# Loading and splitting the projection weight, and loading the first tiles of cross-attention, in the stage before it

## The diff under test

Folding's `wk`, `sq` and `bo` move into a tile `early` that shares its memory with the new `wo_parts`, the room of the split projection weight. After the products that read `wv` are made, folding loads `Wo` into `wv`'s room; ScalarE rounds it after the last of the folded products, and VectorE splits it after the copy of `sqT`. After the last `wkx` product, which is the last reader of `wqT`, folding loads token tiles 0 and 1 of `x` and `a_sc` and the bias into that room, which is where cross-attention keeps them. The semaphores of these loads live through both stages. Cross-attention drops its own loads, its own split and its waits for them.

```diff
+def rooms_in(spare):
+    room = spare.rearrange("p m t -> p (m t)")
+    wob, xin, aT = room[:, 0:D], room[:, 2 * D:(2 + NT) * D], room[:, (2 + NT) * D:(4 + NT) * D]
+    return wob, xin.rearrange("p (s n) -> p s n", n=D), aT.rearrange("p (s g q) -> p s g q", g=HG, q=P)
+
+def load_token_tile(eng, xin, aT, x, a_sc, tile_loaded, aT_loaded, blk, j):
+    eng.dma_start(xin[:, j, :], x.rearrange("b (t p) d -> (b t) p d", p=P)[blk * NT + j]).then_inc(tile_loaded[j], 16)
+    eng.dma_start(aT[:, j % 2, :, :], a_sc[blk, :, :, j * P:(j + 1) * P].rearrange("g p t -> p g t")
+                  ).then_inc(aT_loaded[j % 2], 16)
...
 def fold_weights(...):
-        wk = sb("W_wk", [P, KC, XH * XDH], F32)
+        wk = early[:, 0:KC * XH * XDH].rearrange("p (k n) -> p k n", k=KC)
         wv = sb("W_wv", [P, KC, XH * XDH], F32)
-        sq = sb("W_sq", [NS, D], F32)
-        bo = sb("W_bo", [1, D], F32)
+        sq, bo = early[0:NS, 6 * D:7 * D], early[0:1, 7 * D:8 * D]
+        wo_hi, wo_lo = wo_parts[:, 0:HG * D], wo_parts[:, HG * D:]
+        wo_given = wv[:, :, :].rearrange("p k n -> p (k n)")[:, 0:HG * D]
+        wob, xin, aT = rooms_in(spare[:, MS:, :])
...
+            sp.wait_ge(made, nth[("vT", len(GROUPS) - 1)] + 1)
+            sp.dma_start(wo_given.rearrange("p (g n) -> p g n", n=D), Wo.rearrange("(g p) n -> p g n", p=P)).then_inc(wo_given_loaded, 16)
+            sp.wait_ge(made, nth[("wkx", KD - 1, len(GROUPS) - 1)] + 1)
+            load_token_tile(sp, xin, aT, x, a_sc, tile_loaded, aT_loaded, 0, 0)
+            sp.dma_start(wob, Wo_b.partition_broadcast(P)).then_inc(bias_loaded, 16)
+            load_token_tile(sp, xin, aT, x, a_sc, tile_loaded, aT_loaded, 0, 1)
...
             take("sqT", sqT[:, :, :], bank[nth["sqT"] % 8][:, 0:KD * NS].rearrange("p (k s) -> p k s", k=KD))
+            dve.wait_ge(wo_rounded, 1)
+            nc.vector.tensor_tensor(wo_lo, wo_given, wo_hi.bitcast(F32), ALU.subtract).then_inc(wo_split, 1)
...
+            act.wait_ge(wo_given_loaded, 16)
+            nc.scalar.activation(wo_hi, wo_given, ACT.Copy).then_inc(wo_rounded, 1)
             for m in range(KD):
                 take(("dwkT", m), dwkT[:, m, :])
...
 def cross_attention(...):
-            load_at(0, 0)
-            sp.dma_start(wo[:, :, :], Wo.rearrange("(g p) n -> p g n", p=P)).then_inc(weights_loaded, 16)
-            sp.dma_start(wob[:, :], Wo_b.partition_broadcast(P)).then_inc(weights_loaded, 16)
-            load_at(0, 1)
...
-            pool.wait_ge(weights_loaded, WAIT_W)
+            pool.wait_ge(bias_loaded, 16)
...
-                    split_wo()
                     split_outputs(0, 0)
...
-                    act.wait_ge(weights_loaded, WAIT_W)
-                    nc.scalar.activation(wo_hi[:, :, :], wo[:, :, :], ACT.Copy).then_inc(wo_rounded, 1)
                     round_outputs(0, 16, 0)
...
-            pe.wait_ge(weights_loaded, WAIT_W)
...
-                        pe.wait_ge(wo_split, 1)
...
 def decoder_layer(nc, names, args):
+            with nc.sbuf_tensor("early", [P, 2 * HG * D], F32) as early:
+                pass
+            wo_parts = folded.enter_context(nc.sbuf_tensor("wo_parts", [P, 2 * HG * D], F32R))
+            bias_loaded = nc.alloc_semaphore("bias_loaded")
+            token_tile_loaded = [nc.alloc_semaphore(f"token_tile_loaded{s}") for s in range(NT)]
+            aT_loaded = [nc.alloc_semaphore(f"aT_loaded{s}") for s in range(2)]
```

More of the change, by code:

```diff
@@ L844 @@
 assert KEYS > P and TAIL >= 0
+def rooms_in(spare):
[6 more added lines that the diff above has]
+                  ).then_inc(aT_loaded[j % 2], 16)
 def fold_weights(nc, sem, spare, ctx768, Wq, Wk, Wv, Wout, bout, slot_query, d_Wq, d_Wk, d_bq, d_bk,
-                 wkx_hi, wkx_lo, vwo_hi, vwo_lo, dqk, dqb):
+                 wkx_hi, wkx_lo, vwo_hi, vwo_lo, dqk, dqb, early, wo_parts, x, a_sc, Wo, Wo_b, bias_loaded, tile_loaded, aT_loaded):
     with ExitStack() as ctx:
@@ L894, in fold_weights @@
         bd_zero = sem("W_bd_zero")
+        wo_given_loaded = sem("W_wo_given_loaded")
+        wo_rounded = sem("W_wo_rounded")
+        wo_split = sem("W_wo_split")
         block = ctx.enter_context(nc.Block())
@@ L1113, in upto, with cross_attention @@
     return min(value, most) if isinstance(value, int) else value
-def cross_attention(nc, sem, x, a_sc, Wo, Wo_b, wkx_hi, wkx_lo, vwo_hi, vwo_lo, dqk, small, spare, x2_sc, xn_sc, xT_sc, s_sc):
-    xv = x.rearrange("b (t p) d -> (b t) p d", p=P)
+def cross_attention(nc, sem, x, a_sc, wo_parts, bias_loaded, tile_loaded, aT_loaded, wkx_hi, wkx_lo, vwo_hi, vwo_lo, dqk, small, spare, x2_sc, xn_sc, xT_sc, s_sc):
     with ExitStack() as ctx:
@@ L1128, in cross_attention @@
         ident = sb("C_ident", [P, P], F32)
-        wo_hi = sb("C_wo_hi", [P, HG, D], F32R)
-        wo_lo = sb("C_wo_lo", [P, HG, D], F32R)
+        wo_hi, wo_lo = (wo_parts[:, r * HG * D:(r + 1) * HG * D].rearrange("p (g n) -> p g n", n=D) for r in range(2))
         aT_hi = sb("C_aT_hi", [P, HG, P], F32R)
@@ L1135, in cross_attention @@
         take = lambda n, size: room[:, n * D:n * D + size]
-        wob = take(0, D)
+        wob, xin, aT = rooms_in(spare)
         xn2 = take(1, D)
-        xin = take(2, NT * D).rearrange("p (s n) -> p s n", n=D)
-        aT = take(6, 2 * HG * P).rearrange("p (s g q) -> p s g q", g=HG, q=P)
         x2 = take(8, 2 * D).rearrange("p (s n) -> p s n", n=D)
@@ L1153, in cross_attention @@
         probT_lo = sb("C_probT_lo", [P, 2, XT, P], F32R)
-        wo = prob[:, :, :, :].rearrange("p s h c -> p (s h c)")[:, 0:HG * D].rearrange("p (g n) -> p g n", n=D)
         pA = ps("C_pA", [P, BLK], F32)
@@ L1165, in cross_attention @@
         ident_ready = sem("C_ident_ready")
[L1166 to L1170, removed]
         aT_rounded = sem("C_aT_rounded")
@@ L1202, in cross_attention @@
         NP = len(TP)
-        WAIT_W = 16 * 2
         def turned_prob(j, g):
@@ L1211, in load_at @@
             def load_at(i, j):
[L1213 to L1216, removed]
-            load_at(0, 0)
-            sp.dma_start(wo[:, :, :], Wo.rearrange("(g p) n -> p g n", p=P)).then_inc(weights_loaded, 16)
-            sp.dma_start(wob[:, :], Wo_b.partition_broadcast(P)).then_inc(weights_loaded, 16)
-            load_at(0, 1)
+                load_token_tile(sp, xin, aT, x, a_sc, tile_loaded, aT_loaded, i % NBLK, j)
             def tick(i, j, valid):
@@ L1307, in probT_low @@
                                         probT_hi[:, j % 2, at, :].bitcast(F32), ALU.subtract).then_inc(probT_lo_ready, 1)
-            def split_wo():
-                dve.wait_ge(wo_rounded, 1)
-                nc.vector.tensor_tensor(wo_lo[:, :, :], wo[:, :, :], wo_hi[:, :, :].bitcast(F32), ALU.subtract).then_inc(wo_split, 1)
             def split_outputs(t, j):
@@ L1470, in tick @@
                     at_least(pe, x1_ready, a)
-                    if isinstance(n, int) and n == 0:
-                        pe.wait_ge(wo_split, 1)
                     at_least(pe, slot_taken, upto(a - LAG_D, TILES))
@@ L2297, in decoder_layer @@
                      for name, shape in (("wkx_hi", [P, KD, XK]), ("wkx_lo", [P, KD, XK]), ("vwo_hi", [P, XT, D]), ("vwo_lo", [P, XT, D]))]
+            with nc.sbuf_tensor("early", [P, 2 * HG * D], F32) as early:
[4 more added lines that the diff above has]
+            aT_loaded = [nc.alloc_semaphore(f"aT_loaded{s}") for s in range(2)]
             phase(fold_weights, qc, a["ctx_768"], xattn("Wq"), xattn("Wk"), xattn("Wv"), xattn("Wout"), xattn("bout"), ffn("slot_query"),
-                         ffn("d_Wq"), ffn("d_Wk"), ffn("d_bq"), ffn("d_bk"), *split, dqk, dqb)
-            phase(cross_attention, a["x"], a_sc, attn("Wo_w"), attn("Wo_b"), *split, dqk, small, spare,
+                         ffn("d_Wq"), ffn("d_Wk"), ffn("d_bq"), ffn("d_bk"), *split, dqk, dqb,
+                         early, wo_parts, a["x"], a_sc, attn("Wo_w"), attn("Wo_b"), bias_loaded, token_tile_loaded, aT_loaded)
+            phase(cross_attention, a["x"], a_sc, wo_parts, bias_loaded, token_tile_loaded, aT_loaded, *split, dqk, small, spare,
                             x2_sc, xn_sc, xT_sc, slot_scores)
```

## What the kernel has to compute

```python
x = x + (softmax_masked(q, k) @ v) @ Wo_w + Wo_b              # x: (2, 2048, 512), Wo_w: (512, 512)

def _L0_xattn_ref(x, context, Wq, Wk, Wv, Wout, bout):        # 8 heads of 128, x is layer-normed
    qh, kh, vh = heads(x @ Wq), heads(context @ Wk), heads(context @ Wv)
    sim = qh @ kh.T * 128 ** -0.5
    mean = sim.mean(-1)
    attn = softmax((sim - mean) * 1.5 + mean)
    return (attn @ vh) @ Wout + bout
x = x + _L0_xattn_ref(_layernorm(x), ctx_768, Wq, Wk, Wv, Wout, bout)

def _L0_ffn_ref(x, slot_query, ...):
    o = q + _mha(q, x, x, d_Wq, d_bq, d_Wk, d_bk, ...)         # q: 16 slots
    ...                                                        # 16 experts, then attention from x to o
```

## The kernel as it stood

| what | value |
| --- | --- |
| time, median of 3 runs | 3382.35 us (3378.8 to 3837.4) |
| the profiled execution: time, span | 3385.04 us, 3383.3 us |
| share of the span busy: PE, DVE, ACT, POOL | 90%, 56%, 32%, 28% |
| PE's granted clock, 1930 to 1935 us | 1.00 |
| the same, 1935 to 1940 us | 0.82 |
| the same, each 5 us from 1940 to 1970 us | 0.50 |
| PE busy, 1955 to 1965 us | 0.00 us |
| DMA busy share, 1955 to 1960 us | 0.88 |
| projection weight `Wo`, 1024 KB, issue to landing | 6.2 us |
| slot weight `d_Wk`, 1024 KB, issued at 1908.01 us, issue to landing | 9.5 us |
| PE's last transpose of `wqT` / last product of `wkx` in folding, about | 1914 us / 1924 us |

### Profiler output for the unedited kernel

How to read it: one execution, slowest core, us unless ns; L and a number is a source line. 1 busy time by engine, 2 the same in 40 slices (tenths; PEclk the granted TensorE clock), 3 DMA queues, 4 the chain that set the end, 5 groups by cost and what they waited for, 6 DMA issues and landing times. The chain is left out here.

```text
span 3383.3 us, 56216 instructions
## 1 busy us (share of the span) xinstructions
PE 3034.2 (90%) x19448; PEld 1704.5 (50%) x19448; DVE 1907.4 (56%) x2294; ACT 1067.1 (32%) x2526; POOL 962.4 (28%) x628
## 2 busy tenths in 40 slices
PE   7997799999999999999999669999999777777788
PEld 6886333333333333333333558888888342332345
DVE  4333778788787878787887435555554510000038
ACT  3222244444444444444444223333333101110113
POOL 0000544544444454444444112222222000000013
PEclk9998699999999999999999779999999888887879
DMA  4455413121221212131212411122111669999944
GB/s 150 149 198 189 95 51 74 45 70 51 57 64 51 73 42 61 52 75 46 66 51 57 140 53 63 62 68 71 62 62 62 230 246 420 420 421 420 420 170 163
DMA packets 189156, 450.10 MB, mean 133 GB/s; under 512 B 18206, under 2 KB 54744, under 8 KB 164393
## 3 DMA queue, kind: packets, MB, share of 16 engines
q1 hardware_dynamic: 181929, 436.73, 37.3%
q10 hardware_dynamic: 7040, 10.77, 0.9%
HBM read 363.28 MB, written 83.89 MB: 132 GB/s over the span
## 5 line engine op out<-in xcount | busy, mean ns | idle before, releaser
L681 ACT ACTIVATE B_e<-B_pS 128x512 f32<-128x512 f32 (+3 forms) x1288 | 621.7, 533 | 894.5 <-PE B_pS L775 459.0
L537 POOL TENSOR_TENSOR B_em<-B_e,B_mask 128x1024 f32<-128x1024 f32 (+1 forms) x322 | 675.5, 2099 | 758.5 <-ACT B_e L681 716.5
L594 DVE TENSOR_REDUCE B_mx<-B_pM 128x4 f32<-128x2048 f32 (+1 forms) x320 | 627.3, 1960 | 43.7 <-PE B_pM L734 22.5
L772 PE MATMUL B_pS<-B_qs,B_ks 128*128 128x512 f32 (+3 forms) x1288 | 505.9, 446 | 26.4 <-issue 23.2
L587 DVE SCALAR_TENSOR_TENSOR B_em<-B_mask,B_e 128x1024 f32<-128x1024 f32 (+1 forms) x322 | 352.7, 1096 | 218.8 <-PE B_pN L802 217.1
L772 PEld LDWEIGHTS B_pS<-B_qs,B_ks 128*128 128x128 f32 x1288 | 229.2, 192 | 342.0 <-issue 226.9
L790 PE MATMUL B_pD<-B_e,B_tiny 128*32 128x512 f32 (+3 forms) x2560 | 309.6, 556 | 0.0
L796 PE MATMUL B_pD<-B_em,B_ones 128*32 128x512 f32 (+3 forms) x2560 | 300.1, 541 | 0.0
L802 PE MATMUL B_pN<-B_em,B_v 128*32 128x512 f32 (+3 forms) x2560 | 293.6, 531 | 0.0
L1987 PE MATMUL E_pI<-ring,hT 128*32 128x512 f32 x1024 | 185.3, 817 | 101.1 <-DMA ring<-in_L_ffn_e_W_dram 58.0
L1910 DVE TENSOR_TENSOR E_ug<-E_pT,bT 128x32 f32 x32 | 5.7, 192 | 445.7 <-PE E_pT L1997 445.7
(11 more groups left out here) (286 smaller groups left out, 4846.8 us busy)
## 6 DMA issues: line engine op xcount, KB each, us to landing
ring<-in_L_ffn_e_W_dram SPq DMA_DIRECT2D x128, 1024.0 KB, 21.8
ring<-in_L_ffn_e_Wg_dram SPq DMA_DIRECT2D x64, 1024.0 KB, 23.6
B_qs<-q_hi SPq DMA_DIRECT2D x72, 256.0 KB, 4.6
B_ks<-k_hi SPq DMA_DIRECT2D x72, 256.0 KB, 3.9
A_xin<-in_x_dram SPq DMA_DIRECT2D x10, 1024.0 KB, 13.3
B_kh<-k_hi SPq DMA_DIRECT2D x36, 256.0 KB, 2.7
B_qh<-q_hi SPq DMA_DIRECT2D x36, 256.0 KB, 3.7
B_qs<-q_lo SPq DMA_DIRECT2D x36, 256.0 KB, 4.0
```

The source lines that it names most:

```text
L537: nc.gpsimd.tensor_tensor(em[:, f % SLOTS_EM, DVE_HEADS:, w0:], e[:, f % SLOTS_E, DVE_HEADS:, w0:], mask[:, DVE_HEADS:, u0:u0 + BLK - w0], ...
L594: nc.vector.tensor_reduce(mx[:, :, qt, c], pM[:, :, 0:w], AX.X, ALU.max).then_inc(max_taken, 1)
L681: nc.scalar.activation(e[:, f % SLOTS_E, h, w0:], pS[:, h % SBANKS, w0:], ACT.Exp, scale=SCALE).then_inc(exp_ready, 1)
L772: last = nc.tensor.matmul(pS[:, h % SBANKS, w0:], ks[:, kb // NT, h, kb % NT * P:(kb % NT + 1) * P], qs[:, qb, h, w0:], start=True, stop=( ...
```

## Forecast, written ahead of the run

The prediction took TensorE's wait for loads at the handover from folding to cross-attention as the limit the change acts on. Its sum was 3382.35 - 12.9 = 3369.5; it predicted 3369 us, range 3363 to 3376.

## On the chip

The edit hardly moved the run time (-0.39%).

| | before | after |
| --- | --- | --- |
| median | 3380.07 us (8 runs) | 3365.37 us (8 runs, 3360.15 to 3370.73) |
| ratio of the two | 1 | 0.9961, 95% interval 0.9951 to 0.9972 |
| span of the profiled execution | 3383.3 us | 3361.7 us |

One of the eight runs before took 3837.4 us and does not count in the ratio.

What follows compares the result with a forecast made beforehand.

Steps and rivals of the forecast that it cites:

- What stays at the handover: Start of cross-attention after the change: rounding and splitting the first attention tile, 0.61 + 0.69 us, plus some 0.4 us between engines.
- The whole removal: Handover from folding to cross-attention: first load issue to first matmul falls from 14.56 to about 1.7 us, so 12.9 us go.
- a chain of loads and not of work: Handover before the change: claimed to be loads, 14.56 us from cross-attention's first load issue to its first matmul.
- The base: Whole kernel before the change: 3382.35 us, from which the forecast subtracted 12.9 us.
- The added work: Folding: ScalarE's rounding (1.91 us) fits a gap of 6.42 us, VectorE's splitting (2.29 us) one of 4.71 us.
- forecast to land by about 1925 us: Folding: projection weight issued near 1911 behind the slot weights, landed by about 1925, ten microseconds before ScalarE comes to it.
- The clock: Start of cross-attention: TensorE still at granted clock 0.50; a shorter pause may shift its rise by one or two microseconds of work.

## Afterwards

### Why the prediction was right

**The main cause.** Before, TensorE stood idle at the start of cross-attention while the projection weight, the bias and the first token tiles were loaded and the weight was rounded and split. From the first instruction of the stage to its first projection, called the handover here, that took 14.56 us, after the change 1.52 us in two traces: 13.04 us are gone. The time fell by 0.39%, or 13.2 us (interval 9.5 to 16.6 us). Three versions, each with a part of the change, line up with it; "late" means in cross-attention, as before the change, and the rest stays in folding:

| version | handover, us | length of cross-attention, us | ratio of time to before | less than before, us: handover / stage / time by the ratio |
| --- | --- | --- | --- | --- |
| before | 14.56 | 692.0 | 1 | |
| weight loaded, rounded and split late | 10.01 | 687.6 | 0.9991 | 4.6 / 4.4 / 3.0 |
| weight loaded early, rounded and split late | 5.12 | 682.8 | 0.9977 | 9.4 / 9.2 / 7.8 |
| token tiles and bias loaded late | 5.05 | 682.0 | 0.9971 | 9.5 / 9.9 / 9.8 |
| the whole change, two traces | 1.52, 1.52 | 678.1, 678.6 | 0.9961 | 13.0 / 13.9 and 13.4 / 13.2 |

Without the handover the stage was 676.5 to 677.7 us long in all six traces, so the handover is what changed in it. The times alone are too noisy to part neighbouring rows; by the medians of the runs made side by side they are 2.6, 6.6, 9.6 and 10.1 us less than before, in the order of the table.

The length of the stage is taken from GpSimd's first write of the identity in it to that in the next. Views by tile give both ends (line, engine, operation: duration ns, first and last start), of the kernel before and then of the first trace of the changed one:

```profile
L47 POOL MEMSET C_ident<- x1: 204/204/204, 1952.8 to 1952.8; 128x128 f32 x1
...
L47 POOL MEMSET D_ident<- x1: 204/204/204, 2644.8 to 2644.8; 128x128 f32 x1
```

```profile
L47 POOL MEMSET C_ident<- x1: 204/204/204, 1948.8 to 1948.8; 128x128 f32 x1
...
L47 POOL MEMSET D_ident<- x1: 204/204/204, 2626.8 to 2626.8; 128x128 f32 x1
```

**What stays at the handover.** It was forecast as rounding and splitting the first attention tile plus 0.4 us of gaps, 1.7 us; it is 1.52. The whole removal was put at 12.9 us and is 13.04. The forecast called the handover before the change a chain of loads and not of work, which its own rows do not bear out: 9.5 of the 14.56 us passed before ScalarE could round, and the other 5.1 us were rounding and splitting. That work is a part of the gain of its own: with everything loaded early and only the weight's rounding and splitting left late, the handover was still 5.12 us, 3.6 us more than with the whole change.

**The base.** The forecast of 3369 us took 12.9 us from 3382.35 us, the median of three runs, one of which took 3837.4 us. The median of eight runs was 3380.07 us, and 3380.07 - 12.9 = 3367.2; measured were 3365.37 us. So about 2.3 of the 4 us by which the forecast time was too high are the base, and the rest is within the interval.

**The two parts.** They do not add up. With the weight alone put back 8.5 us of the 13.0 return (10.01 - 1.52), with the tiles and the bias alone put back 3.5 us, and together 13.0. Had the two merely waited side by side, the longer one alone would have set the end and some 8.5 us would return; what returns is even more than 8.5 + 3.5 = 12.0 us. The rows show why: the other loads hold up the weight's own rounding. Before the change the weight was issued 0.87 us after the first load and had landed 6.2 us after its issue, at about 1959.9 us, but ScalarE's wait counted the bias as well, which landed at about 1962.3, and so rounding began 9.5 us after the first load was issued. Loaded alone, the weight could be rounded 5.07 us after its issue. The 4.4 us between are the later issue (0.9), the longer landing (1.1) and the wait for the bias (2.4). In the trace of before the profile names the load of the bias as what released the rounding.

**The added work.** It was forecast to fall into gaps of 6.42 us on ScalarE and 4.71 us on VectorE, and it does: VectorE ended the splitting at 1937.31 us and took up its next work at 1939.30, when TensorE was ready. Folding lasted as long with the weight's load, rounding and splitting as without them (63.59 and 63.69 us of GpSimd's idle time, in two traces with the last 32 products at the same 7.09 us). Nor do the early loads hold TensorE up: from its first transposition of the query weight to its first product with `sqT` it took 24.79 us before and after the change, and 24.78 to 24.79 us in the other four traces. The rows, before and then after:

```profile
1910.68 3.66 PE L1034 MATMUL W_bank<-W_ident,qc 128*128 128x128 f32 x32
...
1935.47 4.54 PE L1069 MATMUL W_bank<-W_sqT,qc 128*128 128x16 f32 x32 [1.23 <-DVE W_sqT L949]
```

```profile
1909.31 3.66 PE L1063 MATMUL W_bank<-W_ident,qc 128*128 128x128 f32 x32
...
1934.10 5.09 PE L1098 MATMUL W_bank<-W_sqT,qc 128*128 128x16 f32 x32 [1.23 <-DVE W_sqT L974]
```

The weight was forecast to land by about 1925 us and landed near 1918.9, with 14 us to spare. The Trainium skill, page "DMA: Bandwidth & Descriptors", section "Rules for kernel authors", advises to issue a DMA early, compute, and wait on its semaphore late; the trace agrees, as the load that held TensorE at the handover is waited for by nobody here.

**The clock, the step that was forecast too narrowly.** The forecast had the start of cross-attention at the granted clock of 0.50, as the end of folding, with one or two microseconds of work at a changed clock from the shorter pause. In the first trace after, the 32 products that end folding took 3.79 us (275 ns for one), against 7.09 us (421 ns) at a granted clock of 0.50 before: 3.3 us from this alone. In the second trace of the same program they took 7.09 us again. So the larger effect of the clock sat at the end of folding, where the forecast had none, and it comes and goes between executions of one program; whether the short duration also occurs in the kernel before is not shown, as it has one trace. The first 2.2 us of projections were at 0.50 in both traces, as forecast. From the first projection until VectorE took the result it was 5.31 us before and 4.45 and 4.82 us after. That the shorter pause brought this is not shown: in the three other versions, whose pauses lie between, it was 5.10, 5.49 and 5.50 us.

The mean granted clock of the runs rose from 0.9316 (23 runs) to 0.9333 (6 runs beside them). That needs no second cause: taking 13 us at a clock of 0.50 out of the kernel gives (0.9316 x 3380 - 0.50 x 13) / 3367 = 0.9333 by itself. In the eight runs of the result it was 0.9341, and what lies beyond 0.9333 there is not explained.

**The 21.6 us between the two profiled executions.** Self-attention and what stands ahead of it ended 1.1 us earlier, folding was 3.0 us shorter, cross-attention 13.9, dispatch 1.9, the experts 0.7 and the last stage 1.0 us. Of folding and cross-attention only the second gain repeats: in the second trace of the changed kernel folding was 64.8 us long, 0.4 us more than before, and cross-attention 13.4 us shorter. Dispatch, which the change does not touch, was between 102.7 and 106.3 us in the six traces. A single pair of traces would have credited the change with half as much again as it gives.

### What to carry to other kernels

At a stage boundary read the time from the stage's first instruction to its first matmul, not only the total of idle time: what remains there after a prefetch is the work that cannot start earlier, and the difference is the gain, one for one, when the following stage merely moves ahead. Move everything that the first matmul waits for, its rounding and splitting included, since each part left behind (5.05, 5.12 or 10.01 us here) sets the end by itself. Put the added steps where the engine demonstrably waits for another one, and where the room they load into had its last reader.

### What the runs showed of the hardware

The granted clock of a stretch can differ between two executions of one program. These windows of 5 us are the first and the second trace of the same kernel, at nearly the same place in folding and the handover (window, length, busy time and instructions of PE, PEld, DVE, ACT, POOL, then PE's granted clock, DMA share, GB/s):

```profile
1935.00:1940.00 5.00, 5.00 (x31) 5.00 (x31) 2.93 (x5) 0.00 (x0) 0.00 (x0) 0.62 0.00 0
1940.00:1945.00 5.00, 4.31 (x28) 3.91 (x26) 0.33 (x2) 2.39 (x4) 0.00 (x0) 0.69 0.01 3
1945.00:1950.00 5.00, 2.49 (x28) 2.33 (x27) 2.02 (x4) 0.63 (x1) 0.96 (x6) 0.99 0.00 0
```

```profile
1940.00:1945.00 5.00, 4.89 (x23) 4.49 (x23) 0.97 (x5) 1.86 (x4) 0.00 (x0) 0.50 0.00 0
1945.00:1950.00 5.00, 4.42 (x21) 4.42 (x21) 0.69 (x1) 0.53 (x1) 0.00 (x0) 0.50 0.02 3
1950.00:1955.00 5.00, 3.19 (x21) 2.99 (x20) 0.82 (x3) 0.63 (x1) 0.60 (x4) 0.50 0.00 0
```

In the first the clock fell and was back at the 2.4 GHz level for the last products, in the second it stayed at 1.2 GHz to the end of folding, although TensorE had the same instructions and the same small matmuls before. The Trainium skill, page "TensorE: Matmul & The Clock Gate", Part 1, section "What's actually happening", says of the start of a kernel that the number of matmuls at the low clock is "run-variable" for one and the same kernel; these two traces show as much in the middle of a kernel, with 3.79 and 7.09 us for the same 32 products.

The same load of 1024 KB, that of the projection weight, had landed 5.1 us after its issue when alone, 6.2 us beside the token tiles and the bias, and 9.4 and 9.0 us behind the slot weights in folding. A bias of 2 KB that is broadcast to 128 partitions moves 256 KB; issued behind the weight, it landed 8.0 us after its issue, later than the weight itself.
